# Graph attention: the edge masks written by eight 128-column comparisons with a scalar in place of two 512-column comparisons of two tensors

## The diff under test

The two `tensor_tensor` comparisons of 128 x 512 become eight `tensor_scalar` comparisons of 128 x 128, whose scalar is a column of `rel` and which also multiply by -BIG, so that `far` holds 0 or -BIG. The identity `ident4` holds 1 in place of -BIG, and ScalarE's two activations scale by 1/BIG in place of -1. The registers that are loaded one visit ahead (`foresee`, `taken`) stay as they are.

```diff
@@ ScalarE, attention
-  a.activation(hotT[:, r].rearrange("p t e -> p (t e)"), phT[:], ACT.Copy, scale=-1.0, bias=1.0)\
+  a.activation(hotT[:, r].rearrange("p t e -> p (t e)"), phT[:], ACT.Copy, scale=1.0 / BIG, bias=1.0)\
...
-  a.activation(hot[:], far[:, r], ACT.Copy, scale=-1.0, bias=1.0).then_inc(ev["hot_"].sem, 1)
+  a.activation(hot[:], far[:, r], ACT.Copy, scale=1.0 / BIG, bias=1.0).then_inc(ev["hot_"].sem, 1)
@@ VectorE, once, before the visits
-  c(v_.tensor_scalar(ident4[:], identf[:].unsqueeze(1).to_broadcast([P, H, P]), -BIG, None, ALU.mult))
+  c(v_.tensor_copy(ident4[:], identf[:].unsqueeze(1).to_broadcast([P, H, P])))
@@ VectorE, fars(t0, t1), called as fars(0, 4) and fars(4, 8) in each visit
-  ins = v_.tensor_tensor(far[:, r, t0:t1], iotab[:].unsqueeze(1).to_broadcast([P, t1 - t0, P]),
-                         rel[:, r % 2, t0:t1].unsqueeze(2).to_broadcast([P, t1 - t0, P]), ALU.not_equal)
+  for t in range(t0, t1):
+      ins = v_.tensor_scalar(far[:, r, t, :], iotab[:], rel[:, r % 2, t:t + 1], -BIG, ALU.not_equal, ALU.mult)
```

## The program it belongs to

```python
Wh_src, Wh_dst = Wh[src], Wh[dst]                    # 4 heads of 32
attn = leaky_relu((concatenate([Wh_src, Wh_dst], -1) * a[None]).sum(-1), 0.2) + edge_feat @ W_e.T
max_v = maximum(segment_max(attn, dst, N), -1e9)
exp_v = exp(attn - max_v[dst])
denom = segment_sum(exp_v, dst, N)
alpha = exp_v / (denom[dst] + 1e-9)
agg = segment_sum(alpha[..., None] * Wh_src, dst, N)
out = layer_norm(gelu(agg.reshape(N, 128)))
...
x = x + L0(relu(layernorm(x)), ...)                  # attention, then L1, L2, L3 in the same manner
```

## Baseline

| | us |
|---|---|
| median of 3 runs (lowest to highest) | 9480.04 (9475.78 to 9484.09) |
| profiled execution, its own time | 9482.44 |
| its span | 9480.8 |
| busy in the span: VectorE (DVE) | 5507.4 |
| GpSimd (POOL) | 6533.9 |
| TensorE matmul (PE) | 5219.2 |
| ScalarE (ACT) | 2460.1 |

### Its profile

How to read it: one execution, slowest core, us unless ns; L and a number is a source line. 1 busy time by engine, 2 the same in 40 slices (tenths; PEclk the granted TensorE clock), 3 DMA queues, 4 the chain that set the end, 5 groups by cost and what they waited for, 6 DMA issues and landing times. The chain is left out here.

```text
span 9480.8 us, 147414 instructions
## 1 busy us (share of the span) xinstructions
PE 5219.2 (55%) x37721; PEld 4645.3 (49%) x38033; DVE 5507.4 (58%) x16969; ACT 2460.1 (26%) x8224; POOL 6533.9 (69%) x6790
## 2 busy tenths in 40 slices
PE   6677777777423333333336777777773333333334
PEld 5566666666323333333325777777772333333333
DVE  6899999999742222222247888888884222222223
ACT  2566666666520000000032333333331000000001
POOL 2677777777347777777726777777763777777774
PEclk6899999999755555555557888888885565565556
DMA  5222222222222222222232222222223222222223
GB/s 187 67 53 52 52 52 52 52 53 52 62 71 53 53 53 53 53 53 53 53 90 62 60 59 59 59 60 59 59 54 101 53 53 53 53 53 53 53 53 105
DMA packets 485154, 587.47 MB, mean 62 GB/s; under 512 B 234979, under 2 KB 363559, under 8 KB 485069
## 3 DMA queue, kind: packets, MB, share of 16 engines
q0 software_dynamic: 227104, 500.09, 20.7%
q1 hardware_dynamic: 257742, 86.41, 3.7%
q10 hardware_dynamic: 224, 0.10, 0.0%
HBM read 520.64 MB, written 65.45 MB: 62 GB/s over the span
## 5 line engine op out<-in xcount | busy, mean ns | idle before, releaser
L485 POOL DMA_INDIRECT s_rows<-table,s_slots x3328 | 3156.6, 948 | 1095.4 <-issue 1005.1
L1347 PE MATMUL s_pagg<-s_hot,s_rows 128*128 128x128 f32 x6656 | 1545.9, 426 | 2688.9 <-DMA s_rows<-table,s_slots 2688.9
L1347 PEld LDWEIGHTS s_pagg<-s_hot,s_rows 128*128 128x128 f32 x6656 | 1439.7, 328 | 2795.1 <-issue 2795.1
L485 POOL DMA_INDIRECT a_rows<-table,a_slots x1664 | 1644.6, 988 | 572.6 <-issue 487.4
L485 POOL DMA_INDIRECT p_rows<-table,p_slots x1664 | 1578.9, 949 | 553.8 <-issue 506.8
L1516 PE MATMUL p_pagg<-p_hot,p_prod 128*128 128x128 f32 (+1 forms) x9984 | 1451.1, 318 | 544.8 <-issue 490.2
L1331 DVE TENSOR_TENSOR sums<-sums,s_pagg 128x128 f32 x416 | 120.0, 288 | 2795.8 <-PE s_pagg L1347 2795.8
L1516 PEld LDWEIGHTS p_pagg<-p_hot,p_prod 128*128 128x128 f32 (+1 forms) x9984 | 1416.2, 221 | 579.7 <-issue 579.7
L1116 DVE TENSOR_REDUCE a_tmax<-a_pz 128x4 f32<-128x512 f32 x1664 | 1132.4, 684 | 16.4 <-PE a_pz L922 6.3
L922 PE MATMUL a_pz<-a_partsT,a_pick 96*128 96x128 bf16 x6656 | 663.0, 223 | 126.9 <-DVE a_tmax L1116 71.6
L1424 ACT ACTIVATE p_prod<-p_rows,p_fac 128x128 f32<-128x128 f32 x1664 | 508.8, 388 | 594.2 <-DMA p_rows<-table,p_slots 594.2
(11 more groups left out here) (261 smaller groups left out, 7371.2 us busy)
## 6 DMA issues: line engine op xcount, KB each, us to landing
s_rows<-table,s_slots POOLq DMA_INDIRECT x3328
a_rows<-table,a_slots POOLq DMA_INDIRECT x1664
p_rows<-table,p_slots POOLq DMA_INDIRECT x1664
x<-n_xout SPq DMA_DIRECT2D x42, 448.0 KB
table<-n_hout SPq DMA_DIRECT2D x42, 448.0 KB
t_eft<-in_ef POOLq DMA_DIRECT2D x14, 960.0 KB
shx<-t_fac SPq DMA_DIRECT2D x14, 960.0 KB, 5.6
p_fac<-shx SPq DMA_DIRECT2D x208, 64.0 KB
```

The source lines that it names most:

```text
L485: g.indirect_dma_start(rows[:, r, t, 0:width], None, table, bass.IndirectOffsetOnAxis(slots[:, r * G + t:r * G + t + 1], 0)).then_inc(land ...
L1347: ins = pe.matmul(pagg[:, q, 0:P], rows[:, r, t, :], hot[:, q, t, :], start=(t == 0), stop=(t == G - 1))
```

## Expected

The prediction took VectorE to bound the attention layer, with GpSimd close behind. Eight comparisons at 1.30 us against 1.22 us gave +17 us over 208 visits, other groups +35 us; it took +22 us: 9502 us, range 9462 to 9555 us.

## Measured

The edit hardly moved the run time (+0.21%).

The changed kernel takes 9496.77 us (median of 12 runs, 9488.83 to 9525.46) against 9479.67 us for the kernel before (12 runs): a ratio of 1.0021, 95% interval 1.0012 to 1.003. It is slower by about 17 us by the medians and 20 us by the ratio, which is a difference clear of the noise, but a small one.

A forecast was written before the change was run, and what follows sets the result against it.

The forecast's parts named there:

- VectorE as the bound: Attention layer: VectorE, busy 387.45 of 400 us, passes added or removed instruction time on nearly whole, 208 times.
- GpSimd follows close behind: Attention layer: 307 gathers at about 1.25 us fill 384 of 400 us; faster VectorE wins at most some 4%.
- 0.16 us from start to start: Each new VectorE comparison: f32 pitch 0.19 us, less 0.03 us for a rate doubled again in bf16.
- The bad case of the prediction: New VectorE comparisons: bf16 stays at the f32 rate, 0.20 us each, +0.38 us a visit, 9559 us.
- What rides along: Attention layer: multiplication rides along, ScalarE's constants and the identity cost nothing, TensorE does the same work.
- 0.08 us a visit: VectorE, attention layer: eight comparisons at 1.30 us against 1.22 us for the old two, +17 us over 208 visits.
- worse case: VectorE comparisons in the attention layer: other f32 groups of eight ran at up to 0.21 us, which would be +35 us.
- +22 us: Whole kernel: the increase the prediction took, after naming +17 us and +35 us, giving 9502 us.
- The case on the other side: New VectorE comparisons: bf16 neighbours overlap better than f32, 0.13 us each, 1.04 us a visit, -37 us, 9443 us.

## Afterwards

### Why the prediction was right

**The main cause.** The kernel is slower by 17 us (9496.77 against 9479.67 us, ratio 1.0021, interval 1.0012 to 1.003) because VectorE, which sets the pace of the attention layer, needs more time for eight comparisons of 128 columns than it needed for two of 512 columns: 1.323 us a visit against 1.228 us, from start to next start, averaged over the layer. The layer, from its first visit to its last, went from 2169.7 to 2192.8 us in the traces, and 19.7 of these 23.1 us are the comparisons.

**What bounds the layer.** The prediction took VectorE as the bound, from 387.45 us busy of 400. That held: with eight more comparisons a visit, writing a tile nobody reads, the kernel took 9798.35 us, 302 us more than the changed one, the full 8 x 208 x 0.163 = 271 us and some more. It also said that GpSimd follows close behind and leaves at most about 4% of the layer to a faster VectorE. With comparisons for only four of eight tiles the kernel took 9406.86 us, 72 us below the kernel before, and the layer 2089.2 us in the trace, 80 us or 3.7% below its 2169.7 us; the gathers then ran at 1.26 us each with no more than 0.3 us before any, and VectorE waited for their rows. So the limit was real and about where it was put.

**The cost of a comparison.** The prediction was 0.16 us from start to start, taken from f32 comparisons at 0.19 us less a doubling of the rate for bf16. The trace shows 0.65 us for four, 0.163 us, and 0.165 us as the mean over the layer. That bf16 is faster is shown: with the node numbers read as f32 the pitch was 0.206 us on average and the kernel took 9569.0 us, 72 us more than with bf16. That the rate is just doubled is an estimate: an instruction of the same form with 8 columns takes 0.13 us from start to next start, which leaves 0.07 to 0.08 us to the other columns in f32 and 0.03 to 0.04 us in bf16. The bad case of the prediction, bf16 no faster than f32, was put at 0.20 us a comparison and 9559 us; with f32 it came to 9569.0 us.

The Trainium skill's page "VectorE: DVE Perf Modes", in the section "The perf-mode tier table", gives `tensor_scalar` four elements per cycle in bf16 and two in f32, and only one to an f32 `tensor_tensor`. The traces agree as far as they go: 0.163 against 0.195 us for 128 columns in the stretches shown, and 0.61 us for the 512 columns of the old comparison, whose second tensor is f32.

**Two large terms that nearly cancel.** The net of +17 us hides them. Splitting the old comparison of two tensors into eight, with nothing else changed, cost 105 us (9584.17 against 9479.06 us), since what an instruction costs apart from its columns is paid eight times instead of twice. The form with a scalar then gave back about 87 us (9584.17 less the changed kernel's 9496.77); of these the type of the node numbers is worth 72 us, as reading them as f32 in the form with a scalar showed. The prediction came to nearly the same net from the pitches and priced neither term alone.

The Trainium skill's page "VectorE: DVE Perf Modes", in the section "The TRN2 errata", has a latency that is exposed between instructions and paid once per tile, and advises tiles of 512 elements or more. By that advice the split alone should lose, and it lost 105 us.

**What rides along.** The prediction gave a price of nothing to the multiplication, the identity and ScalarE's constants. With eight comparisons of the same form but without the multiplication, and identity and constants as before, the kernel took 9497.21 us, the changed kernel's time within its spread. ScalarE's two activations kept their medians, 1024 against 1023 ns and 1048 against 1048 ns.

**The sum.** The prediction added up 0.08 us a visit to +17 us, named +35 us as a worse case, and took +22 us, a value between the two and not a sum. The medians differ by 17 us, the ratio gives 20 us. The worse case was added up wrongly: it belongs to f32 groups at 0.21 us a comparison, and with the prediction's own 0.03 us off for bf16 that is 0.18 us, 1.44 us a visit and about +46 us. So that +22 us lies so near is in part luck, while the +17 us rests on pitches that the trace confirms. The case on the other side, 0.13 us a comparison and 9443 us, lay below the lower end of the range, 9462 us; it did not come. In the profiled executions the layer grew by 23 us, 0.11 us a visit, of which the comparisons' pitch, averaged over the layer, explains 0.095 us; what makes the remaining 3 us stays open. With every comparison made twice such a surplus was larger, 24 us of the 295 us by which the layer grew, most of it around the addition that makes `attn`.

### What to carry to other kernels

Price small instructions by the distance between their starts, not by their durations: 267 ns of mean duration were 163 ns of cost here. A faster form of an instruction can still lose when it must be issued four times as often: at 128 columns most of its 0.163 us no longer depends on the columns, as the same form with 8 columns takes 0.13 us from start to next start. Before shortening the busiest engine look how close the next one is: leaving out four of the eight comparisons, 0.65 us a visit, returned 90 us of 136 us, because GpSimd's gathers took over.

### What the hardware showed that was not expected

- Instructions that were added to the full VectorE cost the kernel somewhat more than their pitch: making every comparison twice added 302 us for 1664 comparisons, 0.181 us each, against 0.163 us between starts in the groups shown.
- A gather on GpSimd that is reported as busy may contain waiting: in a stretch of the kernel before, two gathers that directly follow a reported wait for VectorE show 1.42 and 1.44 us, most others 0.94 us. The mean over 1600 us was 989 ns before, 964 ns after the change and 949 ns with doubled comparisons, while the waits that are reported as waits for VectorE grew from 26.8 to 52.3 and 285.0 us. GpSimd's busy time in these 1600 us fell with it, from 1213.0 to 1168.8 and 1013.2 us, and its gathers from 1227 to 1213 and 1068. That part of the busy time is hidden waiting is the likely reading; no run here isolates it.
